# Storing a half tile of convolution output with one DMA over 56 adjacent partitions in place of four over 14 each

### Which function is being tuned?

```python
# x: 16 images, 192 channels, 56 x 56, f32
y_pw = bn(einsum('bchw,oc->bohw', x, pw_w)) + x
y = gelu(bn(dwconv13x13(y_pw)) + bn(y_pw * dw1_w))            # depthwise, one filter per channel
# block on tokens (pixels), C = 192
xs = layernorm(y)
xi = a0*xs + a1*dw1x1(xs) + a2*dw3x3(xs) + a3*dw5x5(xs)        # "omni": folded into one 5x5 depthwise
k, v, r = xi @ wk.T, xi @ wv.T, sigmoid(xi @ wr.T)
v = wkv(v, k) along rows, then along columns                   # running maximum and decayed sums
tok = y + gamma1 * ((r * v) @ wo.T)
xf = omni(layernorm(tok))                                      # second 5x5 depthwise
out = tok + gamma2 * sigmoid(xf @ ffn_wr.T) * (square(relu(xf @ ffn_wk.T)) @ ffn_wv.T)
```

### What was edited?

A half tile's four stores become one, over the 56 partitions in their order. Since the plane's column stride is four row strides, the partition stride in device memory becomes the row stride. The stores of the channel sums at the end of the 13x13 stage are merged in the same way, and the counts on the semaphores follow. Bytes and pieces of 2 KB stay as they were.

```diff
 def store_tiles(eng, plane, tile, first, signal):
     for half in range(2):
-        for o in range(TR):
-            at = half * HALF + o
-            eng.dma_start(dram(plane.t, plane.at(0, o, 0, first + half * sets * SET),
-                               [[plane.col, TW], [TW * plane.col, NT], [1, sets * plane.set]]),
-                          tile[at:at + TR * (TW - 1) + 1:TR].rearrange("p s h b c i -> p s (h b c i)")
-                          ).then_inc(signal, 16)
+        eng.dma_start(dram(plane.t, plane.at(0, 0, 0, first + half * sets * SET),
+                           [[plane.row, TP], [TW * plane.col, NT], [1, sets * plane.set]]),
+                      tile[half * HALF:half * HALF + TP].rearrange("p s h b c i -> p s (h b c i)")
+                      ).then_inc(signal, 16)
...
-STORES = 16 * 2 * TR
+STORES = 16 * 2
...
-            for o in range(TR):
-                sp.dma_start(dram(sums_dst.t, sums_dst.at(0, o),
-                                  [[sums_dst.col, TW], [TW * sums_dst.col, NT], [1, B * 2 * SL]]),
-                             both[o:o + TR * (TW - 1) + 1:TR, :, :]).then_inc(sums_stored, 16)
-            sp.wait_ge(sums_stored, TR * 16)
+            sp.dma_start(dram(sums_dst.t, sums_dst.at(0, 0), [[sums_dst.row, TP], [TW * sums_dst.col, NT], [1, B * 2 * SL]]),
+                         both[:, :, :]).then_inc(sums_stored, 16)
+            sp.wait_ge(sums_stored, 16)
```

### Where does the old version spend its time?

One profiled execution on the slowest core, in us unless ns is written; L12 is line 12 of the kernel. 1 busy time (PEld: TensorE's weight loads), 2 busy tenths in 40 slices (PEclk: granted clock), 3 DMA queues, 4 the chain that ended last, 5 costly groups with the idle time before them and its releaser, 6 DMA issues. The chain is left out here.

```text
span 928.5 us, 14266 instructions; the slowest of 8 cores (904.4 to 928.5 us)
## 1 busy us (share of the span) xinstructions
PE 666.3 (72%) x5310; PEld 524.0 (56%) x5310; DVE 563.0 (61%) x754; ACT 513.4 (55%) x1089; POOL 324.0 (35%) x305
## 2 busy tenths in 40 slices
PE   0893599990992496784671675079608999999997
PEld 0892488870872253221330575058507888888886
DVE  1524255564992068899999983189723555555554
ACT  0464156551551267788787887255324656556563
POOL 5131000000000057789898630530032444435352
PEclk9996699995897597897786788579958999999999
DMA  6876764433365914014000007676569800000000
GB/s 140 227 205 158 230 178 147 159 98 104 132 183 149 182 29 79 1 37 85 0 1 0 1 0 168 187 197 208 175 168 180 172 16 31 16 30 16 31 16 30
DMA packets 63056, 96.66 MB, mean 104 GB/s; under 512 B 10186, under 2 KB 46267, under 8 KB 62939
## 3 DMA queue, kind: packets, MB, share of 16 engines
q1 hardware_dynamic: 59078, 91.79, 37.8%
q0 software_dynamic: 1248, 3.65, 1.5%
q10 hardware_dynamic: 2661, 0.31, 0.4%
HBM read 60.51 MB, written 35.22 MB: 103 GB/s over the span
## 5 line engine op out<-in xcount | busy, mean ns | idle before, releaser
L1918 POOL TENSOR_TENSOR hidden_part<-hidden_whole,hidden_part 128x448 fp32r<-128x448 f32 x84 | 94.0, 1157 | 144.3 <-ACT hidden_part L1897 144.3
L256 PE MATMUL omni_ps<-conv_windows,conv_bands 114*56 114x112 f32 x1536 | 83.2, 266 | 32.7 <-DVE conv_windows L1024 30.9
L256 PEld LDWEIGHTS omni_ps<-conv_windows,conv_bands 114*56 114x56 f32 x1536 | 76.3, 133 | 42.4 <-issue 30.5
L1807 PE MATMUL f_out_ps<-hidden_part,ffn_wv_parts 128*128 128x448 f32 (+1 forms) x420 | 92.0, 374 | 0.7 <-POOL hidden_part L1918 0.7
L1807 PEld LDWEIGHTS f_out_ps<-hidden_part,ffn_wv_parts 128*128 128x128 f32 (+1 forms) x420 | 73.3, 180 | 14.5 <-POOL hidden_part L1918 5.5
L256 PE MATMUL dw_ps<-conv_windows,conv_bands 116*56 116x112 f32 (+1 forms) x1536 | 79.0, 261 | 0.0
L256 PEld LDWEIGHTS dw_ps<-conv_windows,conv_bands 116*56 116x56 f32 x1536 | 73.7, 131 | 9.0 <-ACT conv_out L833 7.3
L1953 DVE TENSOR_SCALAR hidden_whole<-f_hid_ps 128x448 f32<-128x448 f32 x84 | 52.2, 622 | 32.2 <-POOL hidden_part L1918 20.7
L1079 ACT ACTIVATE conv_out<-omni_ps 120x224 f32<-120x224 f32 x96 | 28.4, 388 | 70.1 <-PE omni_ps L256 28.6
L1353 PE MATMUL proj_ps<-mixT_ends,kvr_weights_ends 128*128 128x448 f32 x126 | 64.6, 597 | 0.0
L1351 PE MATMUL proj_ps<-mixT_low,kvr_weights_low 128*128 128x448 f32 x84 | 43.7, 604 | 27.4 <-ACT k_all L1415 26.6
(11 more groups left out here) (206 smaller groups left out, 1619.1 us busy)
## 6 DMA issues: line engine op xcount, KB each, us to landing
conv_windows<-x_pointwise SPq DMA_DIRECT2D x48, 208.0 KB
conv_windows<-y_gelu SPq DMA_DIRECT2D x28, 288.0 KB
conv_windows<-tok SPq DMA_DIRECT2D x24, 288.0 KB
x_pointwise<-conv_windows SPq DMA_DIRECT2D x8, 672.0 KB
y_gelu<-conv_out SPq DMA_DIRECT2D x48, 112.0 KB
att_mix<-conv_out SPq DMA_DIRECT2D x48, 112.0 KB
ffn_mix<-conv_out SPq DMA_DIRECT2D x48, 112.0 KB
ffn_tok<-tok SPq DMA_DIRECT2D x8, 672.0 KB
```

Of the source, the lines that this page charges most:

```text
L256: mm = pe.matmul(bank[half * HALF:half * HALF + TP, :, :, lo:hi], bands[0:ROWS[k], at:at + TP], windows[0:ROWS[k], :, half * SETS + q // S ...
L1807: return pe.matmul(bank, rounded(w), rounded(x), start=start, stop=stop)
L1918: pool.tensor_tensor(rounded(kk[n % 2][1][:, h, :]), whole[h % KW], kk[n % 2][0][:, h, :], ALU.subtract).then_inc(kl_ready, 1)
```

### How long did it take before?

| what | value |
|---|---|
| median of 3 runs | 928.07 us (924.31 to 928.87) |
| profiled execution | 930.33 us; span of its slowest core 928.5 us, the eight cores 904.4 to 928.5 us |
| busy share of the span | TensorE 72%, VectorE 61%, ScalarE 55%, GpSimd 35% |
| 13x13 stage, 110 to 215 us | TensorE busy 98.35 of 105 us, DMA share 0.50 |
| omni 1, last VectorE operation on windows | starts at 280.90 us; such operations follow one another without a gap from 228.67 us |
| omni 2, last VectorE operation on windows | starts at 663.80 us; without a gap from 620.50 us |
| end of the last convolution on TensorE | 286.60 us (omni 1), 669.49 us (omni 2) |
| stores of the three convolution planes | 48 DMAs of 112 KB each, issue 781 to 2042 ns, median 782 ns |
| DMA share and rate, 240 to 320 us | 0.60 at 161 GB/s |
| highest DMA rate of a fortieth of the span | 230 GB/s |

### Faster or slower?

Run time went down by 2.9%.

The kernel after takes 900.07 us (median of 4 runs, 899.51 to 900.35) against 927.98 us before; the ratio is 0.971, 95% interval 0.969 to 0.973, so the kernel is 2.7 to 3.1% faster. The profiled execution took 899.88 us, with spans of 883.9 to 898.1 us on the eight cores. In some executions of the kernel before and of three variants the cores of one die show a lower granted clock and the time is 2 to 6% longer; the ratios leave these out, the medians of three experiments don't and would be 0.3 to 0.8 us lower without them.

A forecast was written before the change was run, and what follows sets the result against it. The prediction took SyncE's queue, held by store issues, to pace the hand-overs after the stages. Gains of 9 us (omni 1), 11 us (omni 2) and 3 us (13x13 end) sum to 23 us: 905 us, 892 to 918 in 8 cases of 10.

The forecast's parts named there:

- 3, 9 and 11 us: Gains forecast at the end of the 13x13 stage, after omni 1 and after omni 2.
- The total of 23 us: Sum of the gains forecast for the three hand-overs; what follows was to be shifted whole.
- 1 us for a store over 56 adjacent partitions: SyncE's queue: 0.48 us read from loads, about 1 us allowed; a group's stores hold some 2 us, not 6.6.
- the forecast's other side: Issue time grows with pieces, bytes land in one late burst: some 2 us lost per stage, 934 us; slower 0.05.
- six of eight issues taken away: SyncE's queue, each group's stores: six of eight issues go, shortening a hold of 6.59 us to some 2 us.
- ScalarE's 7.66 us: Omni 2: ScalarE held back until an output tile's eight stores have landed; 7.66 us counted as gain.
- 4.6 us of issue: Omni 2 hand-over: 4.6 us of issue counted as gain beside ScalarE's 7.66 us.
- The wrong term: Omni 2: ScalarE's wait for a free output tile, 7.66 us, counted as a gain.
- the forecast of 11 us: Omni 2 hand-over: ScalarE's 7.66 us and 4.6 us of issue, less 1 us.
- its loss of 1 us: Omni 2 hand-over: 1 us taken off the sum of ScalarE's 7.66 us and 4.6 us of issue.
- The loss to the DMA engines: Omni 1 hand-over: about 3 MB of loads and 0.9 MB of stores press on the DMA engines; 3 us lost.
- 12 had been reckoned: Omni 1: last stores start at about 288 us instead of 295.7 and end 4.6 us sooner, 12 us in all.

### Why was the prediction right, and which steps of it were not?

The main cause: SyncE's queue, held by issues, paced the hand-over from each omni stage to the next (from TensorE's last convolution matmul to the next stage's first matmul), and the change takes most of that hold away. A group's stores held the queue for 6.6 us before and hold it for 0.8 us after. With the hold varied by other means the time rises and falls with it: 937.3 us at 8.0 us, 928.0 at 6.6, 908.6 at 4.4, 904.3 at 3.3 and 900.1 at 0.8. The hold acts twice. The last group's stores end sooner by their own hold, and they start sooner because the holds of the groups before no longer add up: in omni 1 they started 8.2 us after TensorE's last convolution before, as the mean of the cores, and start 0.7 us after it now.

**The place was right.** The prediction put the gain into the three hand-overs alone, at 3, 9 and 11 us, and forecast 905 us within 892 to 918. Measured as the mean of the cores they gave 4.0, 10.4 and 10.6 us, and no other stretch changed by more than 0.2 us. The total of 23 us became 27.9 us in the median of the slowest core and 25.0 us in the mean of the cores. The other 3 us are a spread of the cores: in the profiled executions the slowest was 11.5 us above the mean before and 6.1 us after (4.6 to 10.7 us in sixteen more executions of the kernel before, 4.2 to 6.0 us in three more of the kernel after). A part of that spread stands in the preparation, which the change doesn't touch (94.5 to 106.2 us on the eight cores before, 95.5 to 102.8 us after); why is open.

**The price of an issue was over-estimated.** The prediction allowed 1 us for a store over 56 adjacent partitions because of its four pieces a partition. It takes 0.45 us in the median (0.31 to 0.58 us in omni 1), and it did not grow with the pieces:

```profile
L167 SPq DMA_DIRECT2D att_mix<-conv_out x12: 307/454/578, 241.3 to 281.1; - x12
```

This also is why the forecast's other side, an issue paid by the piece, did not come: with two stores a half tile, over every second partition, one of 112 pieces took 0.78 us at least, as one of 56 pieces did before.

**The count of issues was taken for the whole cause, and the price of an issue is another.** The prediction reckoned with six of eight issues taken away and let the price of one rise from 0.78 to 1 us. With eight DMAs a group kept, but each over 14 adjacent partitions in place of every fourth, the kernel took 908.6 us: an issue fell from 782 to about 500 ns, and in the two omni hand-overs that alone brings 12.9 of the 21.0 us. With the price kept at 782 ns and four DMAs a group in place of eight (two for each half tile, over every second partition), it took 904.3 us, and that brings 19.0 of the 21.0 us. The two add up to more than the whole, so the gain can't be divided into a share of each: either shortens the hold, and below about 3.3 us a shorter hold brings little more.

**ScalarE's wait was counted as a gain of its own, and it is none.** For omni 2 the prediction added ScalarE's 7.66 us to 4.6 us of issue. With a third output tile in omni 1 of the kernel before, ScalarE's 19.6 us of waiting for stores vanished there, and the time stayed (ratio 0.999, interval 0.997 to 1.001). The same was not tried in omni 2. What counts there by the queue's rows: the last stores started 10.0 us after TensorE's last convolution before and 0.7 us after it now, 9.4 us won, and the hold shrank by 5.8 us; of these 15.1 us, 2.8 us are given back: the loads behind the stores hold the queue for 7.29 us in place of 3.92, and land 0.6 us closer to their last issue. That leaves the 12.3 us by which the idle time fell on the slowest cores (23.73 to 11.40). The wrong term had about the right size, it seems, because ScalarE's wait is the same lag of the queue seen from another engine. That the forecast of 11 us came out is in part luck: its 12.3 us were 2.8 us less than the 15.1 us won, and its loss of 1 us was 1.8 us less than the 2.8 us given back.

**The loss to the DMA engines was foreseen and about right in omni 1.** On the slowest cores the stores start 8.4 us sooner after the last convolution and hold the queue 5.8 us less, 14.2 us in all where 12 had been reckoned; 3.8 us are lost where 3 had been. The 3 us were an estimate from about 3 MB of loads behind the stores, and that reading was wrong: they are 16 DMAs of 112 KB, 1.8 MB. The loss shows in the DMA share of the hand-over, here from the view of stretches (stretch, length, busy us of TensorE, weight loads, VectorE, ScalarE, GpSimd, then granted clock, DMA share, GB/s), first before, then after:

```profile
289.00:302.00 13.00, 0.00 (x0) 0.00 (x0) 0.00 (x0) 0.00 (x0) 0.00 (x0) 0.54 0.53 151
302.00:315.00 13.00, 0.55 (x3) 0.58 (x4) 0.17 (x1) 1.28 (x1) 0.00 (x0) 0.50 0.87 192
```

```profile
281.00:292.50 11.50, 0.00 (x0) 0.00 (x0) 0.00 (x0) 0.00 (x0) 0.00 (x0) 0.59 0.76 179
292.50:298.00 5.50, 0.53 (x3) 0.56 (x4) 0.17 (x1) 1.28 (x1) 0.00 (x0) 0.50 0.98 193
```

While the queue was held by the stores, the DMA engines were half idle (0.53); now they are busy for 0.76 and then 0.98 of the time. The last step from 3.3 to 0.8 us of hold brings only 1.2 us of idle time in omni 1, where the step from 6.6 to 4.4 us brings 6.7 us, for two reasons. At 6.6 us the last stores start 8.2 us after the last convolution and at 4.4 us 3.0 us, while at 3.3 and at 0.8 us it is 0.7 us alike, so there is no lag left to win. And the time behind the stores grows by 1.3 us in that step; the DMA share of 0.98 suggests that the next stage now waits for the bytes, but no run varied these.

The Trainium skill, "DMA: Bandwidth & Descriptors", section "Issuing engines are not separate DMA queues", says that the sequencer's time to start a DMA is usually small beside the DMA itself. In these stages the measurement differs: a group's stores held the queue for 6.6 us, while its 0.9 MB would take about 4 us at 230 GB/s, the highest rate of a fortieth of the span (an estimate from the profile's rate).

The same page, section "Why a DMA increments its semaphore by 16 and not by 1", says that a DMA issued from SyncE uses the largest number of engines up to 16 that divides the slowest dimension of both sides: by that rule an estimate of 14 engines for 14, 28 and 56 partitions alike. No run here shows the engines one by one; the rule would leave no part of the gain to more engines.

### What carries over to other kernels?

Where a stage ends in a store and the next begins with its load, look at the issuing queue's own timeline: if it is held without a gap, the DMAs' issue times are on the path, even where the DMA engines are half idle, and a hold that comes back with every group adds up to a lag. Then look for a layout in which the SBUF side of a DMA covers adjacent partitions, and for fewer DMAs; here either one brought most of the gain, and once the queue has slack, more of either brings little. An engine that waits for a store's landing is not yet a cause: another buffer took 19.6 us of such waiting away here and gave nothing.

### What did the runs show that was not expected?

A store whose SBUF side steps over partitions held SyncE's queue for 769 to 808 ns in the median, with 14 partitions and a step of four as with 28 partitions and a step of two, and with 2 KB as with 64 bytes a piece; over adjacent partitions it was about 500 ns for 14 and 450 ns for 56, at the least 307 ns. In the kernel with six small DMAs added to each group their device-memory side lay in one piece and the issue was as dear. Two kinds of loads that the change doesn't touch say the same from the other side; in the kernel before they are (duration of one issue in ns, least, median, most):

```profile
L157 SPq DMA_DIRECT2D conv_windows<-y_gelu x28: 740/742/772, 156.7 to 257.2; - x28
L141 SPq DMA_DIRECT2D mix_low_and_ends<-att_mix x36: 320/435/1122, 264.8 to 351.5; - x36
```

The first go to every sixth partition, the second to 56 adjacent ones, and both step through device memory column by column. So the step on the SBUF side is what is paid for. And the step need not come with the data: the plane's rows are stored in the order of the partitions, so the four stepped stores of before were a choice of the loop.
